# Squared magnitude of a filtered image: interpolated from 7x7 samples where it was squared and added at every pixel

## The edit

The real and imaginary part are formed at 49 sample points only, once for each third, from the 23 sums (fp32 matmuls with a table of the basis at the samples). ScalarE squares them, VectorE adds the squares and splits the result into three bf16 parts, held in two copies of weights of 113 rows (49 samples at row 0, 49 again at row 64). In stage 3 six matmuls (three for each half of the channels, 113 rows, 512 columns) interpolate the squared magnitude into two PSUM banks with a table that is the same for all thirds and stays in SBUF, loaded in two transfers. ScalarE then takes the positive part (Relu, out of PSUM) and the root in place, each for 1024 elements; the additions of squares by VectorE and GpSimd are gone, and so are the loads of the basis for each chunk. The queries use six PSUM banks, two for each third, where they used four.

```diff
@@ sync
+            sp.dma_start(samp[:, :, :, :], at_samples).then_inc(consts_in, 16)
             sp.dma_start(fwd, fwd_basis).then_inc(fwd_in, 16)
+            sp.wait_ge(s1_extt, 1)
+            sp.dma_start(inv[:, 0:2 * BLOCKS, :], inv_basis[:, 0:2 * BLOCKS, :]).then_inc(inv_in[0], 16)
             sp.wait_ge(s2_dft, NCHUNK)
-            for b in range(THIRDS):
-                sp.dma_start(inv[b], inv_basis[b, 0]).then_inc(inv_in[b], 16)
+            sp.dma_start(inv[:, 2 * BLOCKS:, :], inv_basis[:, 2 * BLOCKS:, :]).then_inc(inv_in[1], 16)
...
-            def load_inv(k, b):
-                sp.wait_ge(s3_ri, HALVES * (THIRDS * (k - 1) + b + 1))
-                sp.dma_start(inv[b], inv_basis[b, bass.ds(k, 1)]...).then_inc(inv_in[b], 16)
@@ gpsimd
-            def pool_squares(k):
-                for h in range(HALVES):
-                    pool.wait_ge(s3_sq, HALVES * (THIRDS * k + THIRDS - 1) + h + 1)
-                    pool.tensor_tensor(squares[h][:, 0, :], squares[h][:, 0, :], squares[h][:, 1, :], ALU.add).then_inc(s3_psum, 1)
-            pool_squares(0)
             with pool.Fori(0, STEPS - 1) as k:
                 gate_add(k, 0)
-                pool_squares(k + 1)
                 gate_add(k, 1)
                 gate_add(k, 2)
@@ scalar
-            def squares_of(k, b):
-                for h in range(HALVES):
...
-                    act.activation(squares[h].rearrange("p r n -> p (r n)"), ps[:, 2 * h:2 * h + 2, :].rearrange("p a n -> p (a n)"),
-                                   ACT.Square).then_inc(s3_sq, 1)
-            def roots_of(k, b):
-                for h in range(HALVES):
...
-                    act.activation(mag[b][:, h * CHUNK:(h + 1) * CHUNK], squares[h][:, 0, :], ACT.Sqrt).then_inc(s3_mag, 1)
+            def sample_squares(b):
+                act.wait_ge(s2_coef, b + 1)
+                act.activation(parts_sq[b], ps[0:SROWS, 2 + b, :], ACT.Square).then_inc(s2_sq, 1)
+            def magnitude(k, b):
+                c = THIRDS * k + b
+                act.wait_ge(s3_ri, c + 1)
+                if not isinstance(k, int) or k >= 1:
+                    act.wait_ge(s3_q, 2 * (THIRDS * (k - 1) + b + 1))
+                act.activation(mag[b], ps[:, 0:HALVES, :].rearrange("p a n -> p (a n)"), ACT.Relu).then_inc(s3_pos, 1)
+                act.wait_ge(s3_pos, c + 1)
+                act.activation(mag[b], mag[b], ACT.Sqrt).then_inc(s3_mag, 1)
@@ vector
-            dve.wait_ge(s2_coef, 2)
-            splits[0] = 0
-            split(s2_split, coef[:, :, :], ps[:, 0:2, 0:C], [const("mask_0"), const("mask_1")], resid, part, picked)
-            dve.tensor_copy(junk[:, :], const("magic")).then_inc(s2_done, 1)
+            def sample_parts(b):
+                lo, hi = slice(0, SECOND), slice(SECOND, SROWS)
+                whole, left, again = level_sq[b], left_sq[b], parts_sq[b][:, 0:C]
+                dve.wait_ge(s2_sq, b + 1)
+                done2(dve.tensor_tensor(whole, parts_sq[b][:, 0:C], parts_sq[b][:, C:2 * C], ALU.add))
+                done2(dve.tensor_copy(coef_a[0:SROWS, b, :], whole))
+                done2(dve.tensor_tensor(left, whole, coef_a[0:SROWS, b, :], ALU.subtract))
+                dve.tensor_copy(coef_b[lo, b, :], coef_a[lo, b, :])
+                done2(dve.tensor_copy(coef_a[hi, b, :], left[hi, :]))
+                done2(dve.tensor_tensor(again[hi, :], left[hi, :], coef_a[hi, b, :], ALU.subtract))
+                dve.tensor_copy(coef_b[hi, b, :], again[hi, :]).then_inc(s2_done, 1)
+            for b in range(THIRDS):
+                sample_parts(b)
...
-            def add_squares(k, b):
-                for h in range(HALVES):
-                    dve.wait_ge(s3_sq, HALVES * (THIRDS * k + b) + h + 1)
-                    dve.tensor_tensor(squares[h][:, 0, :], squares[h][:, 0, :], squares[h][:, 1, :], ALU.add).then_inc(s3_sum, 1)
@@ vector, stage3, for each third b of step k
-                    if query:
-                        if b + 2 < THIRDS:
-                            add_squares(k, b + 1)
-                        elif ahead and b == THIRDS - 1:
-                            add_squares(k + 1, 0)
@@ tensor
             pe.wait_ge(s2_sums, 1)
-            for i in range(2):
-                pe.matmul(ps[:, i, 0:C], const(f"sel_{i}")[0:3 * NFUN, :], sums, start=True, stop=True).then_inc(s2_coef, 1)
-            pe.wait_ge(s2_done, 1)
+            for b in range(THIRDS):
+                for i in range(2):
+                    ins = pe.matmul(ps[0:SROWS, 2 + b, i * C:(i + 1) * C], samp[:, b, i, :], sums, start=True, stop=True)
+                ins.then_inc(s2_coef, 1)
             def invert(k, b):
-                pe.wait_ge(inv_in[b], 16 * (k + 1))
+                c = THIRDS * k + b
+                if isinstance(k, int) and k == 0:
+                    pe.wait_ge(s2_done, b + 1)
+                    pe.wait_ge(inv_in[0], 16)
+                elif b == 0:
+                    pe.wait_ge(inv_in[1], 16)
+                if not (isinstance(k, int) and c == 0):
+                    pe.wait_ge(s3_pos, c)
                 for h in range(HALVES):
-                    if not (isinstance(k, int) and k == 0 and b == 0):
-                        pe.wait_ge(s3_sq, HALVES * (THIRDS * k + b - 1) + h + 1)
                     cs = slice(h * P, (h + 1) * P)
-                    pe.matmul(ps[:, 2 * h, :], coef[:, 0, cs], inv[b][:, 0, :], start=True, stop=False)
-                    pe.matmul(ps[:, 2 * h, :], coef[R2_AT:R2_AT + R2, 1, cs], inv[b][R2_AT:R2_AT + R2, 1, :], start=False, stop=True)
-                    pe.matmul(ps[:, 2 * h + 1, :], coef[0:RI, 1, cs], inv[b][0:RI, 1, :], start=True, stop=True).then_inc(s3_ri, 1)
+                    for n, w in enumerate((coef_a, coef_a, coef_b)):
+                        ins = pe.matmul(ps[:, h, :], w[0:SROWS, b, cs], inv[:, bass.ds(BLOCKS * k + n, 1), :]...,
+                                        start=n == 0, stop=n == BLOCKS - 1)
+                ins.then_inc(s3_ri, 1)
             def query(k, b):
                 c = THIRDS * k + b
-                last = (c - 1, c - 3, c - 2)[b]
...
-                    if not isinstance(k, int) or last >= 0:
-                        pe.wait_ge(s3_qmax, 2 * last + jj + 1)
-                product(k, b, mag[b], (6, 7) if b == 1 else (4, 5), wq_s, bq_s[:, :], lambda h: pe.wait_ge(s3_mag, HALVES * c + h + 1), s3_q, used)
+                    if not isinstance(k, int) or k >= 1:
+                        pe.wait_ge(s3_qmax, 2 * (c - THIRDS) + jj + 1)
+                product(k, b, mag[b], (2 + 2 * b, 3 + 2 * b), wq_s, bq_s[:, :], lambda h: pe.wait_ge(s3_mag, c + 1), s3_q, used)
```

More of the change, by code:

```diff
@@ L65 @@
 NFUN = 23
[L68 to L84, removed]
+GRID = 7
+SAMPLES = GRID * GRID
+SECOND = 64
+SROWS = SECOND + SAMPLES
+BLOCKS = 3
 CF = {}
 at = 0
-for name, width in (("ident", P), ("sel_0", P), ("sel_1", P), ("mask_0", 3), ("mask_1", 3), ("mask_b", 3), ("part", 1), ("magic", 1)):
+for name, width in (("ident", P), ("mask_b", 3), ("part", 1), ("magic", 1)):
     CF[name] = (at, at + width)
@@ L97, in layer_kernel @@
 def layer_kernel(nc, x, wq, wv, bq, bv, wr, b2, br, w1, b1, w2, const_f, const_i, const_b, fwd_basis,
-                 inv_basis, out):
+                 at_samples, inv_basis, out):
     f32, bf16, i32 = mybir.dt.float32, mybir.dt.bfloat16, mybir.dt.int32
@@ L136, in layer_kernel @@
         fin = sb("fin", [P, 6, HALVES])
-        coef = sb("coef", [P, 2, C], bf16)
         qmax = sb("qmax", [P, TPC, GROUPS, THIRDS])
@@ L153, in layer_kernel @@
         arena = sb("arena", [P, 10752], until=early)
+        samp = sb("samp", [3 * NFUN, THIRDS, 2, SROWS], until=early)
+        coef_a, coef_b = (sb(f"coef_{x}", [P, THIRDS, C], bf16, until=early) for x in "ab")
         early.close()
@@ L221, in layer_kernel @@
         sums = words(0, C)[0:3 * NFUN, :]
-        resid, part, picked = ([words(at_ + step * n, 2, C, dt=dt).rearrange("p (a n) -> p a n", a=2) for n in range(count)]
-                               for at_, step, count, dt in ((256, 2 * C, 2, f32), (1280, C, 3, bf16), (2048, 2 * C, 2, f32)))
+        parts_sq = [words(3072 + 2 * C * b, 2, C)[0:SROWS, :] for b in range(THIRDS)]
+        level_sq = [words(4608 + C * b, C)[0:SROWS, :] for b in range(THIRDS)]
+        left_sq = [words(5376 + C * b, C)[0:SROWS, :] for b in range(THIRDS)]
         x_again = [words(3072 + 1024 * b, 1024) for b in range(THIRDS)]
-        squares = [words(6144 + 1024 * h, 1024).rearrange("p (r n) -> p r n", r=2) for h in range(HALVES)]
         mag = [words(1024 * b, 1024) for b in range(THIRDS)]
-        inv = [words(9216 + 512 * b, 1024, dt=bf16).rearrange("p (s n) -> p s n", s=2) for b in range(THIRDS)]
+        inv = words(6144, STEPS * BLOCKS, CHUNK, dt=bf16).rearrange("p (s n) -> p s n", n=CHUNK)[0:SROWS, :, :]
         u_w = words(0, TILES)
@@ L280, in layer_kernel @@
         s2_split = sem("s2_split")
+        s2_sq = sem("s2_sq")
         s2_sums = sem("s2_sums")
@@ L283, in layer_kernel @@
```

(134 more changed lines are left out.)

## The program it belongs to

```python
a = jnp.abs(x)                                   # x: 256 x 96 x 96
mn = a.min(axis=(1, 2), keepdims=True)
ptp = a.max(axis=(1, 2), keepdims=True) - mn
q = jnp.floor(255.0 * (a - mn) / ptp)
f = jnp.fft.fftshift(jnp.fft.fft2(q), axes=(-2, -1))
m = zeros(96, 96); m[48-2:48+2, 48-2:48+2] = 1   # 16 frequencies, -2..1 each way ('high_pass')
FQ = jnp.abs(jnp.fft.ifft2(jnp.fft.ifftshift(f * m, axes=(-2, -1))))
Query = einsum('oc,bchw->bohw', Wq, FQ) + bq
# maximum of Query over rows and groups of channels -> mask (the softmax over one batch is 1)
x1 = x + Value * (1 + mask)                      # Value = Wv @ layernorm(x) + bv
# then t = layernorm(x1), router weights, top 4607 tokens, gelu FFN on those, scatter, add
```

## Baseline

| | |
|---|---|
| median of 3 runs | 743.3 us (739.05 to 745.24) |
| span of the profiled execution (its own time is not kept apart) | 742.2 us |
| busy: TensorE, VectorE, ScalarE, GpSimd | 478.4, 596.5, 247.6, 299.8 us |
| mean granted clock of TensorE | 0.807 of full speed |
| chain that ended last | VectorE 44%, TensorE 37%, issue 12% |

### One profiled run, no edit

One profiled execution on the slowest core, in us unless ns is written; L12 is line 12 of the kernel. 1 busy time (PEld: TensorE's weight loads), 2 busy tenths in 40 slices (PEclk: granted clock), 3 DMA queues, 4 the chain that ended last, 5 costly groups with the idle time before them and its releaser, 6 DMA issues.

```text
span 742.2 us, 8259 instructions
## 1 busy us (share of the span) xinstructions
PE 478.4 (64%) x2505; PEld 365.2 (49%) x2512; DVE 596.5 (80%) x1176; ACT 247.6 (33%) x383; POOL 299.8 (40%) x170
## 2 busy tenths in 40 slices
PE   1957785412469968595930000028999999999990
PEld 0846674301325534252520000017889988999890
DVE  5999998999844799999999988957877777778510
ACT  3757773100034533444531611004432233223200
POOL 1425542999102892726456004233032244224231
PEclk9989997755569998777866555557999999999995
DMA  9910000000040233445244470011010111101010
GB/s 293 304 50 0 0 0 1 0 0 0 6 150 29 85 127 129 167 146 183 104 153 172 186 270 0 0 37 50 1 44 30 44 58 56 31 31 58 29 36 22
DMA packets 26996, 57.16 MB, mean 77 GB/s; under 512 B 3667, under 2 KB 15062, under 8 KB 26838
## 3 DMA queue, kind: packets, MB, share of 16 engines
q1 hardware_dynamic: 23030, 47.26, 18.4%
q0 software_dynamic: 3936, 9.52, 4.1%
HBM read 33.03 MB, written 23.74 MB: 76 GB/s over the span
## 4 chain that ended last, share of the span: by engine, by line
DVE 44%; PE 37%; issue 12%; ACT 2%; DVEq 1%; DMA 1%; POOL 1%; SPq 0%; POOLq 0%; ACTq 0%
PE ps L1353 14%; PE ps L1367 14%; DVE unused L934 6%; PE ps L1207 3%; DVE stats L911 3%; DVE arena L793 3%; DVE arena L861 3%; DVE arena L882 2%; DVE vabs L853 2%; DVE qmax L887 2%; DVE stats L774 2%; PE ps L1338 2%; DVE vabs L849 2%; DVE arena L1070 2%; DVE small L747 1%
## 5 line engine op out<-in xcount | busy, mean ns | idle before, releaser
L1207 PE MATMUL ps<-wq_s,arena 128*128 128x256 f32 x288 | 96.2, 463 | 2.2 <-ACT arena L624 2.2
L502 POOL DMA_INDIRECT got<-token_table,idx_get x36 | 37.4, 1040 | 129.5 <-DVE res L1152 104.9
L1367 PE MATMUL ps<-w_hi,hid_hi 128*128 128x256 f32 x288 | 81.3, 282 | 0.0
L1367 PE MATMUL ps<-w_hi,hid_lo 128*128 128x256 f32 x288 | 80.8, 281 | 0.0
L1367 PE MATMUL ps<-w_lo,hid_hi 128*128 128x256 f32 x288 | 80.7, 280 | 0.0
L680 ACT ACTIVATE act_out<-ps,b_s 128x512 f32<-128x512 f32 x72 | 49.6, 689 | 90.7 <-PE ps L1353 90.7
L442 POOL TENSOR_TENSOR rows<-rows,bv_s 128x1024 f32 (+1 forms) x18 | 50.9, 2837 | 69.7 <-ACT rows L575 69.7
L473 POOL TENSOR_TENSOR rows<-rows,gate 128x1024 f32 (+1 forms) x17 | 48.0, 2825 | 67.3 <-DVE gate L899 67.3
L1207 PE MATMUL ps<-wv_s,arena 128*128 128x256 f32 x288 | 71.0, 404 | 2.4 <-ACT rows L575 2.4
L1207 PEld LDWEIGHTS ps<-wq_s,arena 128*128 128x128 f32 x288 | 56.8, 220 | 18.7 <-issue 3.6
L613 ACT ACTIVATE arena<-ps 128x1024 f32<-128x1024 f32 x36 | 34.8, 1015 | 90.3 <-PE ps L1284 90.0
(11 more groups left out here) (180 smaller groups left out, 1088.4 us busy)
## 6 DMA issues: line engine op xcount, KB each, us to landing
token_table<-rows SPq DMA_DIRECT2D x18, 520.0 KB, 3.5
rows<-in_x SPq DMA_DIRECT2D x18, 512.0 KB, 5.2
arena<-in_x SPq DMA_DIRECT2D x18, 512.0 KB, 4.0
out_tokens<-vabs SPq DMA_DIRECT2D x18, 512.0 KB, 4.9
arena<-in_inv_basis SPq DMA_DIRECT2D x18, 256.0 KB, 3.2
w_raw<-in_w SPq DMA_DIRECT2D x2, 1024.0 KB, 7.0
arena<-in_fwd_basis SPq DMA_DIRECT2D x1, 1242.0 KB, 8.7
got<-token_table,idx_get POOLq DMA_INDIRECT x36, 2.9
```

The costliest lines, as they stand in the source:

```text
L502: pool.indirect_dma_start(got[b][:, j, :], None, table[:, :], bass.IndirectOffsetOnAxis(idx_get[:, b, j:j + 1].bitcast(u32), 0)).then_inc( ...
L1207: ins = pe.matmul(o, lhs[:, h * CHUNK + j * P:h * CHUNK + (j + 1) * P], w[:, h, :], start=bias is None and h == 0, stop=h == HALVES - 1)
L1367: ins = pe.matmul(o, x[b][:, t, js], w[:, t, :], start=t == 0 and x is hid_hi and w is w2_hi, stop=last)
```

## Timing with the edit

The kernel now needs 1.6% more time.

The changed kernel takes 753.8 us (753.3 to 754.3, 4 runs) against 743.4 us before: a ratio of 1.016, with a 95% interval of 1.012 to 1.020. It became slower by 10.5 us, where 24.8 us of gain were forecast. The profiled execution took 753.6 us, with a span of 751.8 us.

The account below looks back on a forecast made before the run. Bounds: a serial chain at the head, TensorE for two steps, then VectorE and GpSimd holding each other up. 3 + 2 + 4.8 + 15 = 24.8 us gain, about 718.5 us; range 12 to 30 us or more, or about 765 us with table loads.

Parts of the forecast that it names:

- The head of the stage and its first two steps: From the end of the transform through the two steps paced by TensorE: gains of 3, 2 and 4.8 us, together 9.8 us.
- a shorter chain ahead of the first inverse matmul: Serial chain from the copy of the sums to the first inverse matmul: 5 us instead of 8.0, 3 us less.
- TensorE's inverse matmuls: First two steps: six full-row matmuls per chunk with no wait for squares behind them, some 2 us less over six chunks.
- a pair of additions of squares in which VectorE stood: End of the first two steps: VectorE stands 4.83 us in these additions; removing them was to gain 4.8 us.
- The four later steps: From the third step on, paced by VectorE and GpSimd: 4.3 us on each of three, 2 on the last, 15 us.
- GpSimd's window: GpSimd's working stretch in each later step: shorter by its two additions (2.50 us) and the idle 2.20 us before them, 4.7 us.
- The part behind it: The 14.25 us after GpSimd's working stretch: loses a pair of additions, takes over about one operation the shorter stretch no longer admits.
- The wait did pass on: VectorE while GpSimd works: removing its two additions of squares (6.02 us) pays less, as the next operation waits instead.
- The feared slower way: ScalarE between inverse and query matmuls: if Relu and Sqrt need different tables, 36 changes at 1.28 us, 46 us, about 765 us.

## Looking back

### Why the prediction was wrong

**Main cause.** The new interpolation table of 113 rows is loaded by one of the 16 DMA engines. Its 1356 KB took 55.7 us at 24.9 GB/s, and TensorE stood still for 28.6 us in the second step of the stage. Padded with zeros to 128 rows, nothing else changed, the load took 6.2 us, and the kernel 719.9 us in place of 753.8. One row of padding (114 rows) was enough: 160 GB/s, and 718.4 us in its one run.

**The step that failed.** The prediction summed the operations of the compute engines and put the new transfers at nothing, without a reason; it took the table as present when wanted. The diff shows its shape (113 rows), its issue (after the transform) and the wait (ahead of step 1), and none of them was priced. Before, each of the 18 loads of the basis had 128 rows and landed 3.2 us after its issue in the median, and no wait of TensorE for one is listed from 195 us to the end of the stage, so the trace of before could not warn; the shape could. The Trainium skill states the rule, on the page "DMA: Bandwidth & Descriptors", section "Why a DMA increments its semaphore by 16 and not by 1": a transfer is divided over the largest number of engines, up to 16, that divides the slowest dimension (not of size 1) on both sides. By that rule 113 rows go to 1 engine, 114 to 6, 128 to 16; the busy shares of 0.06, 0.37 and 0.94 agree. The Trainium skill gives, on the same page under "Specifications", some 27 GiB/s for one engine; here the first transfer of the table moved 27 GB/s and the second 24.9 GB/s, and these decide.

**Where the 33.9 us between 113 and 128 rows came from.** GpSimd's first gate product of the stage starts at 268.99 us with 113 rows and at 233.87 us with 128, 35.1 us apart in the profiled runs, and that gap stays to the end. 28.6 us are the stall. 2.3 us lie behind it: the granted clock stands at its lower level, 1.2 GHz, after TensorE had done nothing, and the first six inverse matmuls take 2.74 us where they take 1.30 at 2.4 GHz, the first group of query matmuls behind them 2.14 us (261.42 to 263.56) where it takes 1.27. 4.2 us lie ahead of it: in the profile of the changed kernel the clock rose from 1.2 to 2.4 GHz at about 222 us (before the change at about 220 us), in those of the three trials (113 rows with only the wait moved, 114 rows, 128 rows) at about 212 us. These are the stretches of the rise, before the change, with 113 rows and with 128; the third number from the end is the granted clock as a share of 2.4 GHz:

```profile
219.00:221.00 2.00, 2.00 (x6) 1.30 (x7) 0.33 (x1) 0.00 (x0) 0.00 (x0) 0.69 0.00 0
```

```profile
221.00:223.00 2.00, 2.00 (x7) 1.14 (x6) 0.00 (x0) 0.00 (x0) 0.00 (x0) 0.68 0.07 31
```

```profile
211.00:213.00 2.00, 0.80 (x3) 0.08 (x2) 1.83 (x6) 1.19 (x2) 0.00 (x0) 0.85 0.00 0
```

The changed kernel and the trials have TensorE do the same until then, and the trial with only the wait moved rose early too with the same load under way, so that the load does not explain it; why it rose later stays open.

**The stall has a second condition.** The first transfer brings the table of steps 0 and 1, but TensorE waits for the second one ahead of step 1. With only this wait moved ahead of step 2 the kernel took 736.6 us. That is not all of the loss, as the table came too late for step 2 as well (13.5 us), and since the loads of the image that were issued behind it were held up: GpSimd stood for 23.2 us.

**What was right, and what was right by chance.** Without the stall the kernel with 128 rows stands at 719.9 us, near the 718.5 us that were forecast, but that is in part luck, since the terms were off against each other. Times of GpSimd's first gate product of each step give them: 238.39, 260.53, 293.38, 328.21, 363.03 and 394.17 us before; 233.87, 254.18, 282.85, 311.56, 340.27 and 368.83 us with 128 rows.

- The head of the stage and its first two steps were put at 9.8 us: 3 for a shorter chain ahead of the first inverse matmul, 2 for TensorE's inverse matmuls, 4.8 for a pair of additions of squares in which VectorE stood. They gave 6.4 us (second gate, 260.53 to 254.18).
  - The chain from the copy of the sums to the first inverse matmul shrank by 1.6 us and not by 3. It takes 5.9 us (203.13 to 209.03): the matmuls with the samples of the first third take 2 of the 5.43 us of all three, and VectorE needs 2.6 us for its waited operations. Before it took 7.5 us and not the 8.0 that the prediction read, which end at the second inverse matmul.
  - The 2 us came: from the third chunk on, the inverse matmuls of a chunk take 1.30 us where they took 1.72.
  - Of the 4.8 us nearly nothing was there to win. TensorE was at the last queries of the second step until about 257.1 us, and the additions ended at 257.24 us, so the last maximum would have had to wait all the same; without the additions it would have ended under 0.7 us earlier (an estimate from the end of the queries and the 0.69 us of a maximum). The row of the last group of those queries stands behind this list.
  - At least 1.9 us of the 6.4 is the clock, for which the prediction had no term: the queries of the first chunk took 6.94 us before, partly at the lower level (216.23 to 223.17), and 5.09 with 128 rows (214.40 to 219.49). Whether that belongs to the change is not shown, since with 113 rows the clock rose even later than before.
- The four later steps were put at 15 us and gave 19.0 us (4.2 + 6.1 + 6.1 + 2.6). GpSimd's window, from its first gate product of a step to its last addition of the image, shrank by 4.9 us (20.6 to 15.7), as forecast (4.7). The part behind it, which was to stay near its 14.25 us (a pair of additions less, about one operation more), fell to 13.03 us: as before, three of the four router operations of the first third go into the window, each drawn out to 2.4 us or more (0.47 us behind the window), so that nothing more is left to do behind it, and the second pair of additions (1.28 us) is gone.
- The wait did pass on, as was said: with the additions gone, two of the statistics operations on 12 elements take 2.30 and 2.60 us in GpSimd's window, where they took 1.20 and 1.24 before.

The last group of queries of the second step, before the change (start us, us):

```profile
256.03 1.13 PE L1207 MATMUL ps<-wq_s,arena 128*128 128x256 f32 x4
```

**The feared slower way did not come.** As its strongest way to slower the prediction named a table load of ScalarE at each change between Relu and Sqrt, 46 us in all. In the first chunk of the changed kernel the root starts 0.03 us after the Relu ends (211.65 + 1.02, then 212.70), and the trace lists no table load of ScalarE in the whole stage. The slower outcome was looked for in the wrong place.

### What to carry to other kernels

When a change brings a new transfer, give it a line in the sum like every operation: its rows, when it is issued, when it is first waited for. Look at the outermost dimension of its shape before its bytes: a row count without a large divisor up to 16 cost far more here (113 rows, 55.7 us) than some rows of zeros (128 rows, 6.2 us). In this profile the load was known by a DMA share that stood flat at 0.06 with some 25 GB/s, and by a single long gap that the chain of waits gave to no engine.

### What the runs showed of the hardware

- A load of 113 rows moved 24.9 GB/s with the share of one DMA engine busy; 114 rows in place of 113 raised this to 160 GB/s, 128 rows to 387 GB/s in the 2 us stretch that was compared.
- A load that is issued behind such a load on the same queue lands no earlier than it: with 113 rows and the wait moved, 512 KB of the image, issued at 213.95 us, released GpSimd at 259.6 us, 1 us after TensorE went on with the table (258.4 us), where such a load landed after 3.7 us in the median with the padded table.
- The granted clock rose from 1.2 to 2.4 GHz at about 212 us or at about 222 us after the same work of TensorE; this moved TensorE by 4.2 us between otherwise equal stretches, and the runs do not show what decides it.
